# State outputs taken at the end of the tile, even rows lagging five tiles, raw matrices in five places

### What is the reference?

```python
h = jnp.take(W.T, x, axis=0)                                # (16, 512, 256)
n = layernorm(h)
u = gelu(n @ W_u.T + b_u) * sigmoid(n @ W_g.T + b_g)        # gelu exact
uB = u @ Bm.T
def step(s, uB_t):                                          # over the 512 positions
    s = s @ A.T + uB_t
    return s, s @ Cm.T + D
h = h + scan(step, 0, uB)
n = layernorm(h)
h = h + (silu(n @ wg.T) * (n @ wu.T)) @ wd.T                # wg, wu, wd: int / 127, hidden width 768
```

### What does the change do?

- `LAG` is 5: the even outputs of a tile are made five tiles later, so five sets of them instead of four are made behind the loop of the first stage; the last one goes to `up_ps[:, 2]` just ahead of the transposes of the first tile of `phase_2`. The ring of `v` has one place more.
- `raw` has five places instead of seven; `b_n` and `cm` are loaded to a part of `hres`, and the powers lie in other places.
- In `phase_2` the outputs of state `j + 2` are made at the end of tile `j` (between two down products), not behind the first gate and up products of tile `j + 1`. VectorE adds them ahead of the first gated product of tile `j + 1`, and for the second tile it makes norm and transposes ahead of the second gated product of the first tile.

```diff
-LAG = 4
+LAG = 5
 V_EVEN = LAG + 1
+EARLY_TILES = 4
...
-        raw = sb("raw", [P, 7, KD, DIM], F32, phase1)
+        raw = sb("raw", [P, 5, KD, DIM], F32, phase1)
...
-        power_at = [shared[:, n] for n in range(4)] + [raw[:, n] for n in (2, 3, 4, 5, 6, 0, 1, 2, 3, 4, 5)]
+        power_at = [shared[:, n] for n in range(4)] + [raw[:, n] for n in (2, 3, 4, 0, 1, 2, 3, 4, 0, 2, 4)]
...
+        raw_b, raw_c = (hres[:, STAGED_TILES * GROUPS + n * KD:STAGED_TILES * GROUPS + (n + 1) * KD, :] for n in range(2))
...
             sp.wait_ge(xn_set, 3)
+            sp.wait_ge(mix_done, 3)
+            sp.wait_ge(wlo_set, 1)
             sp.dma_start(raw_gu[:, :, 0], w_gate.rearrange("(k p) n -> p k n", p=P)).then_inc(ld_ff, 16)
...
-            even_half(LAST - 3, s_bank, 0)
+            even_half(LAST - 4, s_bank, 0)
...
-            even_half(LAST - 3, s_bank, 1).then_inc(y_done, 1)
+            even_half(LAST - 4, s_bank, 1).then_inc(y_done, 1)
             pe.wait_ge(pow_set, POWERS)
             scan(3)
-            even_outputs(LAST - 2, xt_ps[:, 0, :])
-            even_half(LAST - 1, xt_ps[:, 1, :], 0)
+            even_outputs(LAST - 3, xt_ps[:, 0, :])
+            even_half(LAST - 2, xt_ps[:, 1, :], 0)
...
                     elif m == 1:
                         pe.wait_ge(p_set, 2)
+                        pe.wait_ge(y_added, TILES)
...
                     gate_up(j, 0)
                     if j == 0:
                         true_outputs(2, EVEN, xt_ps[:, 0, :])
-                    elif j + 1 < LAST:
-                        pe.wait_ge(plo_set, j + 2)
-                        state_outputs(j + 1)
-                    elif j < LAST:
-                        pe.wait_ge(plo_set, j + 2)
-                        true_outputs(LAST, ODD, xt_ps[:, 0, :])
-                    if j > 0:
+                    else:
                         down(j - 1, KH - 2)
...
                     down(j, 1)
                     down(j, 2)
+                    if j + 2 < LAST:
+                        pe.wait_ge(plo_set, j + 3)
+                        state_outputs(j + 2)
+                    elif j + 2 == LAST:
+                        pe.wait_ge(plo_set, TILES)
+                        true_outputs(LAST, ODD, xt_ps[:, 0, :])
                     down(j, 3)
...
             true_state(1, up_ps[:, 3, :])
-            even_outputs(LAST, up_ps[:, 1, :])
+            even_outputs(LAST - 1, up_ps[:, 1, :])
             true_outputs(1, EVEN, s_bank)
+            even_outputs(LAST, up_ps[:, 2, :])
...
-            add_even(LAST, up_ps[:, 1, :])
+            add_even(LAST - 1, up_ps[:, 1, :])
             norm_apply(TILES)
             true_lo(1)
             x_lo(TILES)
+            add_even(LAST, up_ps[:, 2, :])
             true_rows(1, EVEN, s_bank)
 
             for j in range(TILES):
-                hid_mul(j, 0)
                 if j == 0:
                     true_rows(1, ODD, y_bank)
-                    true_rows(2, EVEN, xt_ps[:, 0, :])
                 elif j + 1 < LAST:
                     true_add(j + 1, ODD, xt_ps[:, :, 0:DIM])
                     true_stats(j + 1, ODD)
...
                 elif j < LAST:
                     true_rows(LAST, ODD, xt_ps[:, 0, :])
-                if 0 < j < LAST:
+                hid_mul(j, 0)
+                if j == 0:
+                    true_rows(2, EVEN, xt_ps[:, 0, :])
+                if j < LAST:
                     norm_apply(TILES + j + 1)
                     to_blocks(TILES + j + 1)
                 for m in range(1, KH - 1):
                     hid_mul(j, m)
                     hid_lo(j, m - 1)
-                    if m == 1 and j == 0:
-                        norm_apply(TILES + 1)
-                        to_blocks(TILES + 1)
```

More of the change, by code:

```diff
@@ L244, in _, with load @@
         def _(sp):
-            def load(n, w, loaded):
-                sp.dma_start(raw[:, n, :, :], w.rearrange("(k p) n -> p k n", p=P)).then_inc(loaded, 16)
+            def load(into, w, loaded):
+                sp.dma_start(into, w.rearrange("(k p) n -> p k n", p=P)).then_inc(loaded, 16)
             def store_blocks(n):
@@ L264, in _ @@
             sp.dma_start(idx[:, :, :], x.rearrange("(g p j) -> p g j", p=P, j=CHUNK)).then_inc(ld_idx, 16)
-            load(0, a_t, ld_a)
-            load(6, b_n, ld_b)
-            load(2, wu, ld_u)
+            load(raw[:, 0], a_t, ld_a)
+            load(raw_b, b_n, ld_b)
+            load(raw[:, 2], wu, ld_u)
             sp.wait_ge(first_rows[LAST_GROUP], 16)
-            load(4, bm, ld_bt)
+            load(raw[:, 4], bm, ld_bt)
             sp.dma_start(d_row[:, :], d.partition_broadcast(P)).then_inc(ld_d, 16)
             sp.wait_ge(xn_set, 3)
+            sp.wait_ge(mix_done, 3)
+            sp.wait_ge(wlo_set, 1)
             sp.dma_start(raw_gu[:, :, 0], w_gate.rearrange("(k p) n -> p k n", p=P)).then_inc(ld_ff, 16)
@@ L492, in _ @@
             pe.wait_ge(ld_b, 16)
-            small(up_ps[:, 0, :], raw[:, 6], raw[:, 0]).then_inc(mix_done, 1)
+            small(up_ps[:, 0, :], raw_b, raw[:, 0]).then_inc(mix_done, 1)
             pe.wait_ge(ident_set, 1)
@@ L496, in _ @@
             pe.wait_ge(ld_c, 16)
-            small(up_ps[:, 1, :], raw[:, 6], raw[:, 5]).then_inc(mix_done, 1)
+            small(up_ps[:, 1, :], raw_b, raw_c).then_inc(mix_done, 1)
             power(2, s_bank)
-            small(up_ps[:, 2, :], raw[:, 1], raw[:, 5]).then_inc(mix_done, 1)
+            small(up_ps[:, 2, :], raw[:, 1], raw_c).then_inc(mix_done, 1)
             power(3, y_bank)
@@ L667, in _ @@
             true_state(0, up_ps[:, 2, :])
-            pe.wait_ge(y_added, LAST - 1)
+            pe.wait_ge(y_added, LAST - 2)
             true_outputs(0, EVEN, xt_ps[:, 0, :])
-            even_half(LAST - 1, xt_ps[:, 1, :], 1).then_inc(y_done, 1)
+            even_half(LAST - 2, xt_ps[:, 1, :], 1).then_inc(y_done, 1)
             pe.wait_ge(plo_set, 1)
@@ L679, in _ @@
             pe.wait_ge(yt_added, 2)
-            pe.wait_ge(y_added, TILES)
+            pe.wait_ge(y_added, LAST)
             transposes(TILES)
@@ L690, in _, with load @@
         def _(act):
[L691 to L696, removed]
+            def load(into, w, loaded):
+                act.dma_start(into, w.rearrange("(k p) n -> p k n", p=P)).then_inc(loaded, 16)
+            load(raw[:, 1], a_n, ld_a)
+            load(raw_c, cm, ld_c)
+            load(raw[:, 3], wg, ld_g)
             with nc.allow_non_contiguous_dma("two vectors of 256 values"):
@@ L760, in _ @@
             power_copy(0, s_bank)
-            w_hi(ct, raw[:, 5], ld_c)
+            w_hi(ct, raw_c, ld_c)
             w_hi(wut, raw[:, 2], ld_u)
@@ L782, in _ @@
                 h = FIRST_POWERS + i
-                if LAG <= i < LAST:
+                if EARLY_TILES <= i < LAST:
                     act.wait_ge(ug_done, 2 * i + 2)
@@ L800, in _ @@
                     v_hi(i + 1, 0)
-                if i + 2 <= LAG:
+                if i + 2 <= EARLY_TILES:
                     act.wait_ge(ug_done, 2 * i + 2)
@@ L961, in _ @@
                        0.0).then_inc(zero_set, 1)
-            w_lo(1, ct, raw[:, 5])
+            w_lo(1, ct, raw_c)
             w_lo(2, wut, raw[:, 2])
@@ L1035, in _ @@
             start_lo(0, 0, CHUNKS // 2)
-            add_even(LAST - 3, s_bank)
+            add_even(LAST - 4, s_bank)
             scan_add(3)
             start_lo(1, CHUNKS // 2, CHUNKS - 1)
-            add_even(LAST - 2, xt_ps[:, 0, :])
+            add_even(LAST - 3, xt_ps[:, 0, :])
             def true_sum(i, bank):
@@ L1094, in _ @@
             true_rows(0, EVEN, xt_ps[:, 0, :])
-            add_even(LAST - 1, xt_ps[:, 1, :])
+            add_even(LAST - 2, xt_ps[:, 1, :])
             true_rows(0, ODD, up_ps[:, 0, :])
             true_sum(1, up_ps[:, 3, :])
-            add_even(LAST, up_ps[:, 1, :])
+            add_even(LAST - 1, up_ps[:, 1, :])
             norm_apply(TILES)
```

### What does the profiler show before the change?

How to read it: one execution, slowest core, us unless ns; L and a number is a source line. 1 busy time by engine, 2 the same in 40 slices (tenths; PEclk the granted TensorE clock), 3 DMA queues, 4 the chain that set the end, 5 groups by cost and what they waited for, 6 DMA issues and landing times.

```text
span 575.7 us, 9089 instructions
## 1 busy us (share of the span) xinstructions
PE 565.9 (98%) x3390; PEld 501.8 (87%) x3390; DVE 425.2 (74%) x893; ACT 249.9 (43%) x432; POOL 160.2 (28%) x200
## 2 busy tenths in 40 slices
PE   9999999999999999999999999999999999999997
PEld 7888899899899899887888888888888888888786
DVE  3877677777677634877788798798788788779865
ACT  4655555555354432143443452453353353344343
POOL 6778877766762600000000000000000000000000
PEclk9999999999999999998999999999999999999999
DMA  6262211222210001130431341341242243133122
GB/s 194 83 223 90 83 56 56 69 70 65 75 55 20 20 19 55 38 92 1 129 110 35 113 123 43 93 129 39 90 128 58 73 128 92 39 109 110 38 73 76
DMA packets 27086, 45.88 MB, mean 80 GB/s; under 512 B 4000, under 2 KB 14368, under 8 KB 27040
## 3 DMA queue, kind: packets, MB, share of 16 engines
q1 hardware_dynamic: 22608, 36.09, 20.9%
q0 software_dynamic: 3072, 8.39, 4.9%
q10 hardware_dynamic: 1360, 0.79, 0.5%
HBM read 24.81 MB, written 20.45 MB: 79 GB/s over the span
## 4 chain that ended last, share of the span: by engine, by line
PE 90%; DVE 4%; DMA 2%; ACT 1%; issue 1%; POOL 0%; SPq 0%; POOLq 0%; DVEq 0%; ACTq 0%
PE up_ps L602 29%; PE up_ps L440 15%; PE st_ps L630 14%; PE st_ps L458 8%; PE xt_ps L582 6%; PE st_ps L403 3%; PE st_ps L469 3%; PE xt_ps L469 3%; PE xt_ps L394 3%; PE st_ps L411 2%; DMA raw<-b_n 1%; PE up_ps L547 1%; PE up_ps L411 1%; DVE xn L902 1%; DMA raw<-x_dram 1%
## 5 line engine op out<-in xcount | busy, mean ns | idle before, releaser
L602 PE MATMUL up_ps<-xT,w_ff 128*128 128x512 f32 x768 | 191.1, 395 | 3.2 <-DVE xT L919 2.0
L602 PEld LDWEIGHTS up_ps<-xT,w_ff 128*128 128x128 f32 x768 | 138.7, 188 | 30.4 <-issue 2.2
L832 ACT ACTIVATE work<-up_ps 128x512 f32<-128x512 f32 x96 | 57.1, 595 | 156.5 <-PE up_ps L602 156.5
L630 PEld LDWEIGHTS st_ps<-w_ff,hT 128*128 128x128 f32 x752 | 97.7, 188 | 5.2
L334 POOL TENSOR_SCALAR var_eps<-mv 128x4 f32<-128x4 f32 x32 | 7.5, 234 | 340.0 <-DVE mv L873 339.8
L630 PE MATMUL st_ps<-w_ff,hT 128*128 128x256 f32 x752 | 99.0, 281 | 0.0
L1079 DVE TENSOR_TENSOR work<-up_ps,work 128x512 f32<-128x512 f32 x96 | 65.4, 681 | 33.8 <-ACT work L832 33.7
L440 PE MATMUL up_ps<-xT,w 128*128 128x512 f32 x336 | 84.2, 399 | 0.0
L440 PEld LDWEIGHTS up_ps<-xT,w 128*128 128x128 f32 x336 | 61.3, 188 | 12.8
L326 POOL DMA_INDIRECT hres<-table,idx x64 | 66.2, 1034 | 19.4 <-issue 17.4
L1072 DVE TENSOR_TENSOR hT<-work,hT 128x512 fp32r<-128x512 f32 x96 | 65.5, 683 | 2.2 <-ACT hT L839 0.6
(11 more groups left out here) (101 smaller groups left out, 650.8 us busy)
## 6 DMA issues: line engine op xcount, KB each, us to landing
x_dram<-raw SPq DMA_DIRECT2D x60, 128.0 KB, 2.3
raw<-x_dram SPq DMA_DIRECT2D x15, 512.0 KB, 4.0
out<-hres SPq DMA_DIRECT2D x15, 512.0 KB, 4.9
bv_dram<-bv SPq DMA_DIRECT2D x16, 256.0 KB, 2.0
s_in<-bv_dram SPq DMA_DIRECT2D x16, 256.0 KB, 2.7
hres<-table,idx POOLq DMA_INDIRECT x64, 2.8
hres<-w_gate SPq DMA_DIRECT2D x1, 768.0 KB, 4.6
hres<-w_up SPq DMA_DIRECT2D x1, 768.0 KB, 7.0
```

The source lines that it names most:

```text
L602: mm = pe.matmul(up_ps[:, 2 * (m % 2) + side, :], w_gu[:, ws, k, c:c + P], xT[:, rs, k, :], start=n == 0, stop=n == KD * len(parts) - 1)
L630: mm = pe.matmul(dn_ps[:, r // 2, r % 2, :], hT[:, m % H_SLOTS, hs, c:c + P], w_dn[:, ws, m, :], start=m == 0 and r % 2 == 0 and n == 0, s ...
L832: act.activation(silu[:, m % 2, :], up_ps[:, 2 * (m % 2), :], ACT.Silu, scale=SCALE).then_inc(silu_set, 1)
```

### How fast was the old version?

| | before |
|---|---|
| time, median of 3 runs | 576.28 us (576.23 to 576.77) |
| the profiled execution's own time | 578.36 us |
| its span | 575.7 us, mean granted clock 0.996 |
| TensorE (PE) busy | 565.9 us, 98% |
| VectorE (DVE) busy | 425.2 us, 74% |
| ScalarE (ACT) busy | 249.9 us, 43% |
| GpSimd (POOL) busy | 160.2 us, 28% |
| chain that ended last | PE 90%, DVE 4%, DMA 2%, ACT 1% |

### What was expected?

TensorE, busy 98% of the span, was taken to bound the kernel, so only its idle time and the clock could be won: 3.7 + 0.9 + 1.2 - 1.1 = 4.7 us, 571.6 us from 576.3, range 570.2 to 574.2.

### Faster or slower?

About level: a run takes 0.35% less time than it did.

| | before | after |
|---|---|---|
| time, median of 8 runs each | 576.25 us (575.90 to 577.28) | 574.50 us (573.84 to 574.74) |
| the profiled execution's own time | 578.36 us | 573.90 us |
| its span, mean granted clock | 575.7 us, 0.996 | 570.7 us, 1.000 |
| TensorE busy | 565.9 us | 564.4 us |

The ratio after to before is 0.9965, with an interval of 0.9955 to 0.9976: the change gains 1.75 us, and 574.5 us lies above the forecast of 571.6 us and its range. The spans of the two profiled executions, however, differ by 5.0 us, which is nearly the forecast. So one question is where 3 us went between the profiles and the medians.

The account below looks back on a forecast made before the run.

Parts of the forecast that it names:

- the first term: Ahead of the second tile's gate and up products: TensorE's 2.0 us idle and 1.7 us of slow clock go, 3.7 us.
- The low clock, forecast at 1.7 us: After TensorE's idle time before the second tile: granted clock 0.64 over 4.08 us, 0.94 over 4.00 us, costing 1.7 us.
- The wait, read as 2.0 us: TensorE's longest, ahead of the second tile's gate and up products: 2.0 us, to go with an earlier chain and state outputs.
- The 1.2 us wait near the end: TensorE waits on a VectorE product at 540 to 560 us; last outputs a tile earlier should remove it: 1.2 us.
- The new wait: Before the first tile's fourth gate and up pair: second tile's norm and transposes delay a gated product, about 1.1 us lost.
- The 0.9 us for the lag of five tiles: TensorE's idle time at the first transposes, filled by even outputs moved out of the first stage: 0.9 us gained.

Follow-up runs that it names:

- the second profile: The kernel before, unchanged, run again for another profile and each execution's span and clock: 576.20 us (median of 11), ratio 0.9997.

### Why was the prediction wrong?

The change gains 1.75 us (576.25 to 574.50 us) where 4.7 us were forecast. The main cause of the gain: the outputs of a true state, 2.9 us of matmuls, now stand ahead of the second tile's gate and up products, for which TensorE used to wait, and the last outputs come a tile earlier, which takes away a second wait near the end. Put into the kernel before alone, this move took 3.0 us off the time (575.75 to 572.73 us, ratio 0.9933 to 0.9960). The rest of the change, the earlier norm of the second tile and the lag (the even outputs made five tiles late instead of four), adds nothing to that; by the profiles it takes 0.75 us back.

The step that failed was the size of the first term: that the wait ahead of the second tile, 2.0 us, and the low clock behind it, 1.7 us, would both go and give 3.7 us. It was read from one profiled execution, and that execution was not a common one. The term is worth 1.4 us.

- **The low clock, forecast at 1.7 us, is worth nothing in the medians.** The profile of before had a granted clock of 0.64 over 4.08 us behind a 2.0 us wait. Of 49 later executions of the kernel before none had a mean clock under 0.999, while the profiled one had 0.996. When a wait of 2.2 us was made in the same place by a later load, 3 of 10 executions had the low clock and took 578.74 us in the median; the other seven took 577.27 us. With a wait of 2.8 us it was 3 of 4. So a wait of about this length brings the low clock in part of the executions, at a price of about 1.5 us. What decides between them is not shown; the length of the wait is known only for the profiled execution of each kernel.
- **The wait, read as 2.0 us, was 1.1 us in the second profile.** The load of the second tile's transposed rows, on which it hangs, took 3.31 us there, and 4.24 us in the first one. The three other kernels whose profiles still have this load ahead of a wait (the lag of five alone, and the two with the load made later) show 3.25 to 3.4 us. Why that one load took longer isn't shown. With the outputs moved alone, the next state product comes 1.37 us earlier than in that second profile, counted from the first products of `v`: the wait of 1.10 us and 0.3 us more than the recorded idle time.
- **A warning stood in the table.** The profiled execution's own time was 578.36 us, the median 576.28 us. A profile 2.1 us over the median holds 2.1 us that the median hasn't, and its odd stretches are the first suspects: here 0.9 us of the load and about 1.5 us of the clock.
- **The 1.2 us wait near the end was read rightly.** It was at 544 us, one tile before the last, and no profile with the outputs moved has it. The stretch behind the last state product is 1.5 us shorter without it. What was missed is a small price of the move: the twelve tiles in between take 0.3 us more in all.
- **The new wait was read rightly in kind and place; its size came near in part by luck.** Norm and transposes of the second tile ahead of the second gated product of the first tile were to cost 1.1 us. In the changed kernel the recorded wait is 0.7 us, and the first tile is 1.0 us longer than with the outputs moved alone. What was missed is that this reorder buys nothing: with the state outputs moved, the second tile's input is in time anyway. With the outputs moved and the norm early but the old lag, the first tile is 0.4 us longer than with the outputs moved alone; the other 0.6 us come with the lag, which the forecast did not reckon in here.
- **The 0.9 us for the lag of five tiles was too much.** The wait of the first transposes is filled, but 1.42 us of matmuls were added where 0.9 us were idle, and the tile of the first stage that lost them gets shorter by only 0.8 us, since there ScalarE and VectorE set the end. By the profiles 0.4 us are left at the first state product of the second stage. In the changed kernel they are lost at once: TensorE arrives 0.4 us earlier at the new wait, and VectorE's product, now with one more pair of even rows to add ahead of it, comes 0.15 us later. With the lag alone the time went from 576.35 to 575.84 us (ratio 0.9985 to 1.0002), and with all but the lag it was 573.92 us, no worse than with it.

The table has the starts of four groups of TensorE, in us after the first products of `v`, which leaves out how late the first loads land. Between two columns every kernel has the same matmuls, but for the even outputs, which all lie in the first.

| | first state product of `phase_2` | the next one | the last one | last down products |
|---|---|---|---|---|
| before, first profile (low clock) | 217.18 | 242.02 | 493.23 | 540.32 |
| before, second profile | 216.98 | 239.30 | 490.35 | 537.44 |
| lag of five alone | 216.74 | 239.12 | 490.16 | 537.24 |
| outputs moved alone | 216.97 | 237.93 | 489.29 | 534.87 |
| all but the lag | 217.18 | 238.53 | 489.89 | 535.47 |
| the whole change | 216.76 | 238.68 | 490.04 | 535.62 |

The two profiles of before differ by 0.20 us in the first column, although the kernel is the same: a tile of the first stage takes 12.17 us in the second profile and in that of the outputs moved alone, and 12.19 us in the other four. As it appears between two profiles of one kernel, it is not taken for the effect of an edit. So of the 0.6 us between "outputs moved alone" and "all but the lag" 0.2 us are this pace, and 0.4 us the reorder. With the terms as measured, the sum is 1.4 us for the first wait and 1.5 us for the second, less 0.3 us for the tiles in between and 1.0 us for the new wait, plus 0.4 us for the lag, 2.0 us in all. The second profile of before and that of the change, 0.2 us apart by the pace of the first stage, differ by 1.82 us (537.44 and 535.62 us), and the medians by 1.75 us.

Open: the medians of the three kernels with the outputs moved (574.50 us for the whole change, 573.92 us for all but the lag and 572.73 us for the outputs alone, against 576.25, 576.35 and 575.75 us of before beside them) lie in the order of the profiles, but the intervals of their ratios overlap, so that the new wait's 0.4 and 1.0 us rest on single profiles and the lag's 0.4 us on two. The earlier norm was not run without the moved outputs.

### What carries over to other kernels?

Compare the profiled execution's own time with the median before any term is taken from it; where it lies over the median, take a second profile and sum only what both have. Where an engine that bounds the kernel waits once for a long chain, look for ready work of its own that can stand ahead of the wait: here two profiles of the kernel before had waits of 1.1 and 2.0 us, and with 2.9 us of matmuls put ahead none was left. Starting the chain earlier on top of that gained nothing and cost 0.4 us. Work moved out of a busy stage pays in full only where that engine, and not a chain of others, sets the pace there.

### What did the runs show of the hardware?

- **One wait, two clocks.** With a single wait of TensorE made 2.2 us long, in the middle of matmuls at full clock, 3 of 10 executions of one program had a low mean clock (0.996 or 0.997), and with 2.8 us 3 of 4; the length of the wait is known for the profiled execution of each, and both of these had the low clock. In the profile with 2.8 us eight 128x512 matmuls took 3.65 us behind the wait, 0.46 us each, against 2.02 us for eight elsewhere, and from 262 to 264 us the granted clock was 0.50: the lower of the two levels, 1.2 GHz. The Trainium skill ("TensorE: Matmul & The Clock Gate", Part 1: The HAM clock gate) has exactly two levels, 1.2 and 2.4 GHz, and a monitor that runs freely, not in step with the kernel, so that the point of change varies from run to run; the 3 of 10 agree with that, and don't prove it. Waits of 0.9, 1.1 and 1.2 us were followed by a low clock in no profile of this case.
- **One transfer, two durations.** The same 512 KB load in two executions of the same kernel, with the same transfers beside it, took 4.24 us in one execution and 3.31 us in another, where TensorE's wait hung on it.
